# First tile of x loaded and normed by itself, and a place of its own for each stage of each tile

## The edit

One constant turn of 32 becomes a table with a number for each stage and tile, `STEPS` and `ONCE` get new numbers, tile 0 of x is loaded first under its own semaphore, and the statistics and the inverse deviations of tile 0 stand apart from those of tiles 1 to 7, which become a step `p_st`. The constants that hold the identity (`cst`) get their own semaphore, `ld_i`, too. Of the tables only the steps that start the work are shown, with those of one turn on SyncE.

```diff
-TURN = 32
+START = {
+    "a": (0, 33.6237, 65.3906, 97.3137, 129.3045, 161.3161, 193.21, 225.3569),
+    "b": (0, 32.51, 64.3792, 96.2542, 128.381, 160.2057, 192.0977, 224.0085),
+    "c": (0, 32.0204, 63.9872, 95.8056, 127.9622, 159.8157, 191.7397, 224.3572),
+    "d": (0, 31.6515, 63.7003, 95.8822, 127.7856, 159.2706, 191.9584, 298.5572),
+}
...
     "pe": {   # STEPS
-        "a_T1": 1.066, "a_q": 4.915, "a_s0": 6.975, "a_s1": 8.281, "a_s2": 9.44, "a_s3": 12.173, "a_pv0": 13.46,
-        "a_pv1": 16.116, "a_den": 16.826, "a_sp": 17.665, "a_dl": 21.246, "a_T2": 26.348, "a_ul": 28.676,
+        "a_T1": -0.0227, "a_q": 3.2439, "a_s0": 6.0817, "a_s1": 6.7331, "a_s2": 7.7602, "a_s3": 10.3162,
+        "a_pv0": 12.0913, "a_pv1": 12.1339, "a_den": 13.6532, "a_sp": 15.6132, "a_dl": 20.4427, "a_T2": 24.7281,
+        "a_ul": 26.4483, "b_us": 40.1227, "b_oh": 41.1811, "b_g0": 42.7414, "b_g1": 44.1079, "b_g2": 47.6962,
...
     "dve": {   # STEPS
-        "a_q": 3.942, "a_den": 14.092, "a_sp": 15.803, "a_dl": 19.757, "a_x1": 21.648, "b_rt": 26.34, "b_w0": 43.41,
+        "a_q": -1.0284, "a_den": 11.8313, "a_sp": 15.2535, "a_dl": 18.8772, "a_x1": 19.49, "b_rt": 25.9515,
...
     "sp": {   # STEPS
-        "b_qT": 86.293, "c_tn0": 95.952, "c_tn1": 97.947, "c_tn2": 98.049, "c_tn3": 98.543, "c_tn4": 99.685,
-        "c_tn5": 100.048, "c_tn6": 104.667, "c_tn7": 107.486, "c_tn8": 107.959, "c_tn9": 109.366, "c_tn10": 110.3,
-        "c_tn11": 114.28, "c_tn12": 120.579, "c_tn13": 121.128, "c_tn14": 122.837, "c_tn15": 127.153,
-        "d_xT": 136.006, "d_hT": 153.787, "d_st": 161.776,
+        "b_qT": 96.5623, "c_tn0": 102.2086, "c_tn1": 103.0039, "c_tn2": 106.1013, "c_tn3": 106.3206,
+        "c_tn4": 106.7338, "c_tn5": 107.0812, "c_tn6": 114.5724, "c_tn7": 115.0384, "c_tn8": 115.5244,
+        "c_tn9": 117.2607, "c_tn10": 125.0782, "c_tn11": 127.8529, "c_tn12": 128.6432, "c_tn13": 130.4062,
+        "c_tn14": 131.715, "c_tn15": 132.573, "d_xT": 144.4166, "d_hT": 163.3112, "d_st": 167.9608,
...
     "pe": {   # ONCE
-        "p_k0_0": -97.585, "p_v0_0": -46.122, "p_k1_0": -27.377, "p_v1_0": -23.154, "p_v1_1": -15.343,
-        "p_v1_2": -14.778, "p_v1_3": 8.824, "p_k1_1": 11.385, "p_k0_1": 20.826, "p_k0_2": 22.42, "p_v0_1": 24.596,
-        "p_v0_2": 25.871, "p_v0_3": 30.447, "p_k1_2": 37.914, "p_k1_3": 38.984, "p_am0": 73.597, "p_am1": 91.923,
+        "p_k0_0": -94.2162, "p_v0_0": -41.4855, "p_k1_0": -29.8001, "p_v1_0": -26.9331, "p_v1_1": -26.7023,
+        "p_v1_2": -0.567, "p_v1_3": 7.7911, "p_k1_1": 11.7314, "p_k0_1": 20.4468, "p_k0_2": 21.4752,
+        "p_v0_1": 25.6612, "p_v0_2": 29.4333, "p_v0_3": 32.0927, "p_k1_2": 37.2527, "p_k1_3": 39.6463,
...
     "dve": {   # ONCE
-        "p_v0_0": -45.419, "p_k1a0": -5.413, "p_k1b0": -0.892, "p_k1c0": 6.242, "p_k1a1": 8.914, "p_k1b1": 14.683,
-        "p_v0_1": 23.516, "p_v0_2": 32.302, "p_k1c1": 32.866, "p_v0_3": 34.859, "p_k1a2": 36.92, "p_k1b2": 36.933,
+        "p_v0_0": -68.0679, "p_st": -43.7197, "p_k1a0": -26.1319, "p_k1b0": -15.4064, "p_k1c0": 11.4495,
+        "p_k1a1": 11.6176, "p_k1b1": 22.8005, "p_v0_1": 24.196, "p_v0_2": 26.9358, "p_k1c1": 33.4364,
+        "p_v0_3": 34.1305, "p_k1a2": 35.7325, "p_k1b2": 35.9326, "p_k1c2": 35.939, "p_k1a3": 40.565,
...
 def order(engine):
-    todo = [(TURN * k + at, name, k) for name, at in STEPS[engine].items() for k in range(TILES)]
+    todo = [(START[name[0]][k] + at, name, k) for name, at in STEPS[engine].items() for k in range(TILES)]
...
+            load(xs[:, 0:1, :], a["x"][:, 0:1, :], "ld_x0")
             load(wk0, a["wk0"], "ld_k0")
             for k in range(KD):
                 load(ctxT[:, k, :], a["ctxt"][:, k, :], "ld_k0")
-            load(xs[:, 0:1, :], a["x"][:, 0:1, :], "ld_x")
             load(xs[:, 1:TILES, :], a["x"][:, 1:TILES, :], "ld_x")
...
+            def inverses(lo, hi):
+                pool.wait_ge(S["varx"], 1 + (lo > 0))
+                link(pool.tensor_tensor(rsx[:, lo:hi], vex[:, lo:hi], mhalf[:, lo:hi], ALU.pow))
+                link(pool.tensor_tensor(nmx[:, lo:hi], mvx[:, lo:hi, 0], rsx[:, lo:hi], ALU.mult))
+                pool.tensor_scalar(nmx[:, lo:hi], nmx[:, lo:hi], -1.0, 1.0, ALU.mult, ALU.mult).then_inc(S["rsx1" if lo else "rsx0"], 1)
...
                 if k == 0:
-                    pool.wait_ge(S["varx"], 1)
-                    link(pool.tensor_tensor(rsx[:, :], vex[:, :], mhalf[:, :], ALU.pow))
-                    link(pool.tensor_tensor(nmx[:, :], mvx[:, :, 0], rsx[:, :], ALU.mult))
-                    link(pool.tensor_scalar(nmx[:, :], nmx[:, :], -1.0, 1.0, ALU.mult, ALU.mult))
-                    pool.wait_ge(S["ld_c"], 16 * NLC)
-                    pool.wait_ge(S["vones"], 1)
+                    inverses(0, 1)
+                    pool.wait_ge(S["rsx0"], 1)
...
-            dve.wait_ge(S["ld_x"], 32)
-            for t in range(TILES):
-                v.bn_stats(sx6[:, t, :], xs[:, t, :]).then_inc(S["sx6"], 1)
...
+            dve.wait_ge(S["ld_x0"], 16)
+            spreads(range(1))
+
+            def others(_):
+                dve.wait_ge(S["ld_x"], 16)
+                spreads(range(1, TILES))
```

More of the change, by code:

```diff
@@ L39 @@
 LORA = 2.0
-TURN = 32
+START = {
[4 rows of a table added]
+}
 STEPS = {
     "pe": {
-        "a_T1": 1.066, "a_q": 4.915, "a_s0": 6.975, "a_s1": 8.281, "a_s2": 9.44, "a_s3": 12.173, "a_pv0": 13.46,
-        "a_pv1": 16.116, "a_den": 16.826, "a_sp": 17.665, "a_dl": 21.246, "a_T2": 26.348, "a_ul": 28.676,
[9 rows of a table removed]
[12 rows of a table added]
     },
     "act": {
[7 rows of a table removed]
[7 rows of a table added]
     },
     "dve": {
-        "a_q": 3.942, "a_den": 14.092, "a_sp": 15.803, "a_dl": 19.757, "a_x1": 21.648, "b_rt": 26.34, "b_w0": 43.41,
[5 rows of a table removed]
-        "d_hr": 136.456, "d_hv": 136.595, "d_hq": 137.065, "d_y1": 144.453,
+        "a_q": -1.0284, "a_den": 11.8313, "a_sp": 15.2535, "a_dl": 18.8772, "a_x1": 19.49, "b_rt": 25.9515,
[6 rows of a table added]
     },
     "pool": {
-        "a_xn": -20.623, "a_s0": -8.182, "a_s1": -7.357, "a_s2": -1.999, "a_s3": 0.422, "a_dl": 4.697, "a_x1": 4.765,
-        "b_rt": 14.21, "b_rw": 20.072, "b_t0": 40.843, "b_t1": 46.207, "b_t2": 50.692, "b_x2": 53.181,
-        "b_q1": 54.863, "d_d2": 104.15, "d_xq": 105.507, "d_hv": 124.518, "d_hq": 129.243,
[3 rows of a table added]
     },
     "sp": {
[3 rows of a table removed]
-        "d_xT": 136.006, "d_hT": 153.787, "d_st": 161.776,
[3 rows of a table added]
+        "c_tn14": 131.715, "c_tn15": 132.573, "d_xT": 144.4166, "d_hT": 163.3112, "d_st": 167.9608,
     },
@@ L90 @@
     "pe": {
[4 rows of a table removed]
[4 rows of a table added]
     },
     "act": {
-        "p_k0_0": -121.865, "p_v1_0": -18.655, "p_v1_1": -5.888, "p_v1_2": 2.826, "p_v1_3": 12.687, "p_k0_1": 16.885,
-        "p_k0_2": 26.401, "p_ab0": 69.287, "p_ab1": 86.308, "p_ab2": 94.084,
+        "p_k0_0": -154.1745, "p_v1_0": -11.6281, "p_v1_1": -6.3101, "p_v1_2": 0.5072, "p_v1_3": 12.9721,
+        "p_k0_1": 25.6105, "p_k0_2": 35.7685, "p_ab0": 64.6584, "p_ab1": 71.3856, "p_ab2": 94.8424,
     },
     "dve": {
[4 rows of a table removed]
[5 rows of a table added]
     },
     "pool": {
-        "p_wt": 5.86, "p_tna0": 67.768, "p_tnb0": 69.523, "p_tnc0": 71.372, "p_tna1": 78.059, "p_tnb1": 84.215,
-        "p_tnc1": 93.915, "p_wp": 94.789, "p_tna2": 94.822, "p_tnb2": 103.464, "p_tnc2": 108.393,
+        "p_st": 2.7706, "p_wt": 28.0992, "p_tna0": 68.1443, "p_tnb0": 71.4709, "p_tnc0": 72.6826, "p_tna1": 75.684,
+        "p_tnb1": 80.8523, "p_tnc1": 82.1619, "p_wp": 83.4906, "p_tna2": 84.1398, "p_tnb2": 95.5423,
+        "p_tnc2": 99.6009,
     },
     "sp": {
-        "p_k1c0": -4.078, "p_k1c1": 13.763, "p_k1c2": 34.518, "p_k1c3": 37.91, "p_vT": 53.814, "p_lt": 81.779,
-        "p_ld": 104.284,
+        "p_k1c0": -5.9645, "p_k1c1": 14.0607, "p_k1c2": 18.6947, "p_k1c3": 19.2891, "p_vT": 50.4181, "p_lt": 60.7088,
+        "p_ld": 106.5263,
     },
@@ L352, in step @@
                     for t in range(2):
+                        if u == 0:
+                            sp.wait_ge(S["kzero"], 1)
                         sp.wait_ge(S["kst"], u + 1)
@@ L432, in norm @@
                                    ALU.add).then_inc(S["xn%d" % (number + 1)], 1)
+            def inverses(lo, hi):
[3 more added lines that the diff above has]
+                pool.tensor_scalar(nmx[:, lo:hi], nmx[:, lo:hi], -1.0, 1.0, ALU.mult, ALU.mult).then_inc(S["rsx1" if lo else "rsx0"], 1)
             def xn1(k):
                 if k == 0:
-                    pool.wait_ge(S["varx"], 1)
-                    link(pool.tensor_tensor(rsx[:, :], vex[:, :], mhalf[:, :], ALU.pow))
-                    link(pool.tensor_tensor(nmx[:, :], mvx[:, :, 0], rsx[:, :], ALU.mult))
-                    link(pool.tensor_scalar(nmx[:, :], nmx[:, :], -1.0, 1.0, ALU.mult, ALU.mult))
-                    pool.wait_ge(S["ld_c"], 16 * NLC)
-                    pool.wait_ge(S["vones"], 1)
```

(34 more changed lines are left out.)

## What the kernel has to compute

```python
x = x + _L0_xattn_ref(_layernorm(x), ctx, mask, ...)  # a: attention over 256 keys of the batch, 16 heads, then a layernorm of the result
x = x + _L0_ffn_ref(_layernorm(x), ...)               # b: gated FFN, two of eight LoRA experts for each token
x = x + _L1_xattn_ref(_layernorm(x), ctx, ...)        # c: attention over all 1,024 keys, q, k, v and weights rounded to integers
x = x + _L1_ffn_ref(_layernorm(x), ...)               # d: FFN with ternary weights and 8-bit activations
```

## Where the time went without the edit

| | before |
|---|---|
| median of the runs | 590.1 us |
| the profiled execution's own time | 593.82 us |
| its span | 592.0 us |
| TensorE busy | 475.1 us (80%) |
| VectorE busy | 411.5 us (70%) |
| ScalarE busy | 277.2 us (47%) |
| GpSimd busy | 185.3 us (31%) |
| mean granted TensorE clock | 0.869 |

### One profiled run, no edit

The page is one execution under the profiler, slowest core; times in us unless marked ns, Lnnn a source line. Parts: engine busy times, 40 slices in busy tenths (PEclk is TensorE's granted clock), DMA queues, the critical chain, the costliest instruction groups (busy, mean ns, idle before and its releaser), DMA issues.

```text
span 592.0 us, 9223 instructions
## 1 busy us (share of the span) xinstructions
PE 475.1 (80%) x3342; PEld 290.5 (49%) x3350; DVE 411.5 (70%) x933; ACT 277.2 (47%) x479; POOL 185.3 (31%) x286
## 2 busy tenths in 40 slices
PE   3889786779879988998898989889988889577431
PEld 1546564546545655565465556555654455122200
DVE  0724977116674788879878987778789887878432
ACT  0321222124645555746664675547466565556200
POOL 1324205132736063605332542424142131210111
PEclk9989997769787999999999999789989899655555
DMA  8810131301464344355444645444535664775501
GB/s 309 331 37 1 37 71 35 143 18 37 75 138 90 66 83 83 80 115 95 90 90 81 114 89 90 78 80 90 106 70 106 109 111 82 139 124 106 99 4 27
DMA packets 169580, 55.16 MB, mean 93 GB/s; under 512 B 165696, under 2 KB 167104, under 8 KB 168896
## 3 DMA queue, kind: packets, MB, share of 16 engines
q1 hardware_dynamic: 168672, 53.31, 43.4%
q10 hardware_dynamic: 864, 1.26, 0.6%
HBM read 12.61 MB, written 1.05 MB: 23 GB/s over the span
## 4 chain that ended last, share of the span: by engine, by line
PE 64%; DVE 14%; ACT 9%; issue 5%; POOL 4%; DMA 3%; SPq 0%; POOLq 0%; DVEq 0%; ACTq 0%
PE fC L1172 8%; PE s L1240 7%; PE fC L1175 6%; PE fAB L1077 5%; PE s L976 5%; PE fC L1200 4%; PE fC L1209 4%; PE fAB L976 4%; PE ob L1256 3%; DVE mx L877 3%; ACT arena_c L650 3%; PE fAB L1094 3%; ACT e L619 3%; PE fAB L1123 2%; PE fAB L1286 2%
## 5 line engine op out<-in xcount | busy, mean ns | idle before, releaser
L650 ACT ACTIVATE arena_c<-s,nb,qsc 128x1024 uint16<-128x1024 f32 x128 | 153.7, 1201 | 31.3 <-DVE nb L878 29.8
L877 DVE TENSOR_REDUCE mx<-s 128x1 f32<-128x1024 f32 x128 | 156.0, 1218 | 17.8 <-PE s L1240 16.7
L1240 PE MATMUL s<-k1t,qiT 64*128 64x512 bf16 x256 | 80.0, 422 | 25.3 <-ACT arena_c L650 25.3
L461 POOL TENSOR_SCALAR e<-e,ehi 128x1024 f32<-128x1024 f32 x32 | 39.6, 1239 | 56.0 <-ACT e L619 55.4
L631 ACT ACTIVATE arena_b<-fC 128x256 f32<-128x256 f32 (+1 forms) x48 | 17.5, 365 | 78.6 <-PE fC L1175 77.9
L1175 PE MATMUL fC<-b,arena_b 128*128 128x256 f32 (+1 forms) x192 | 49.2, 380 | 5.5 <-DVE arena_b L846 5.5
L1256 PEld LDWEIGHTS ob<-v1i,arena_c 128*128 128x128 f16 x1024 | 35.5, 98 | 30.6 <-issue 24.9
L1172 PE MATMUL fC<-w,xT 128*128 128x512 f32 (+1 forms) x96 | 48.5, 632 | 0.8 <-ACT arena_b L585 0.6
L1175 PEld LDWEIGHTS fC<-b,arena_b 128*128 128x128 f32 x192 | 34.6, 194 | 29.1 <-DVE arena_b L846 14.2
L619 ACT ACTIVATE e<-fAB 128x1024 f32<-128x1024 f32 x32 | 32.7, 1023 | 31.8 <-PE fAB L1077 31.8
L1077 PE MATMUL fAB<-qbd,k0all 32*128 32x256 f32 x256 | 38.4, 417 | 11.2 <-ACT e L619 9.2
(11 more groups left out here) (203 smaller groups left out, 828.3 us busy)
## 6 DMA issues: line engine op xcount, KB each, us to landing
arena_c<-arena_c SPq DMA_TRANSPOSE x128, 3.1
w<-in_w SPq DMA_DIRECT2D x1, 1408.0 KB, 15.5
w2a<-in_w2a SPq DMA_DIRECT2D x1, 1152.0 KB, 18.3
arena_c<-in_ctxt SPq DMA_DIRECT2D x2, 512.0 KB, 7.1
arena_d<-in_wg SPq DMA_DIRECT2D x1, 1024.0 KB, 4.8
arena_d<-in_wu SPq DMA_DIRECT2D x1, 1024.0 KB, 6.9
arena_d<-in_wd SPq DMA_DIRECT2D x1, 1024.0 KB, 6.3
out_y<-xs SPq DMA_DIRECT2D x8, 128.0 KB, 1.7
```

The lines of the kernel that those rows point to most:

```text
L461: pool.tensor_scalar(e0[:, kt, 2 * pr:2 * pr + 2, :], e0[:, kt, 2 * pr:2 * pr + 2, :], ehi[:, c:c + 1], EM50, ALU.min, ALU.max).then_inc(S ...
L650: act.activation(nq[:, n % NQ, :], SB_[n % 2][:, :], ACT.Exp, scale=qsc[:, k % 2, h:h + 1], bias=nb[:, h:h + 1], accum_out=s255[:, k % 2, ...
L877: link(v.tensor_reduce(mx[:, h:h + 1], SB_[m % 2][:, :], AX.X, ALU.max, negate=True))
L1240: i = mm(SB_[m % 2][:, c * 512:(c + 1) * 512], qiT[lo:lo + 64, k % 2, h // 2, :], k1t[lo:lo + 64, h // 2, c * 512:(c + 1) * 512], start=Tr ...
```

## Forecast, written ahead of the run

The prediction took the kernel as bound by TensorE and its hand-written order. It summed -1.75 (query), -0.7 (delta) and +0.43 (later context), turns zero, to about -2.0 us: 588.0 us, range 582.5 to 593.

## Measured

Run time went up by 1.6%.

The changed kernel takes 599.29 us (median of four runs, 596.01 to 601.15) against 589.7 us of the kernel before (587.79 to 591.4): a ratio of 1.0157, with a 95% interval of 1.0096 to 1.0219. It is slower by 1.6%, about 9.6 us; 588.0 us was forecast, in a range up to 593. Executions of one kernel fall into groups up to 10 us and more apart, the longer ones at a lower granted clock, and ratios compare the shorter group alone.

The account below looks back on a forecast made before the run.

Parts of the forecast that it names:

- That norming tile 0 ahead wins nothing: Start-up: TensorE works without a gap until 23.80 us on context projections, still ordered first, so norming tile 0 early wins nothing.
- That the later context costs 0.43 us: Start-up loads: one more issue ahead of the context, whose transfer TensorE waits for, costs 0.43 us.
- That tile 1's query on VectorE would come 1.75 us sooner by going ahead of the k1 steps: VectorE start-up: query passes the last second-block k1 steps and last v0 addition, could start near 61.9 us; 1.75 us won.
- That the delta of tile 0, put ahead of a k0 projection, wins 0.7 us: TensorE start-up: passing a 2.34 us k0 projection could win 1.4 us; half kept, as a v0 projection precedes the next multiplication.
- That the turns add nothing: Turns after the start: transposes on the queue keep their neighbours, so zero was counted, with several us of doubt either way.
- The way to the other side: New places cost TensorE 0.7 us in each of seven turns, 4.9 us, ending about 593 us; slower was given 0.24.

## Afterwards

### Why the prediction was wrong

The main cause of the measured loss is the new order of the start: where the context projections and the k1 steps (VectorE's rounding and splitting of stage c's keys) stand among stage a of the first two tiles and stage b of the first. With that order undone on the four compute engines, the changed kernel went from 1.0157 of the time before to 1.0023 (interval 0.997 to 1.0077); with only that order and the new loads in place it took 1.0247 (1.0139 to 1.0355). In one trace of each, the changed kernel starts stage c of tile 0 8.17 us later than with that order undone, and its span is 8.1 us longer. The prediction looked at the right stretch and took a loss there for a gain.

**That norming tile 0 ahead wins nothing** was right. TensorE still did the context projections first, and the loads and the split norm alone measured 0.9984 (0.9932 to 1.0037).

**That the later context costs 0.43 us** was too small: tile 0's transpose starts 0.82 us later (24.62 against 23.80 us), which is small beside the loss.

**That tile 1's query on VectorE would come 1.75 us sooner by going ahead of the k1 steps** is the step that failed, and it was the largest term. It assumed that tile 1's transpose could still start near 59.75 us. TensorE's new order puts one v0 projection between tile 0's second transpose and its gate projection, where none stood before, and two more ahead of tile 1's transpose, where one stood. In the changed kernel's timeline of TensorE (start, duration, line, shapes, count, idle before):

```profile
58.24 0.44 PE L1008 MATMUL fAB<-cst,xn 128*128 128x128 f32 x2 [2.59 <-POOL xn L442]
58.51 3.27 PE L1003 MATMUL s<-arena_c 128*128 128x256 f32 x8
61.58 1.40 PE L1003 MATMUL fAB<-a13g,xT 128*128 128x264 f32 x4
62.82 3.62 PE L1003 MATMUL s<-arena_c 128*128 128x256 f32 x16
66.27 0.38 PE L1008 MATMUL fAB<-cst,xn 128*128 128x128 f32 x2
67.13 1.16 PE L1003 MATMUL fAB<-xTa,wq 128*128 128x128 f32 x8 [0.47 <-ACT xTa L602]
```

The gate projection waits for the v0 projection (58.51 to 61.58 us), the transpose of tile 1 for two more (62.82 to 66.27 us). VectorE, which had been given the query first, can do nothing meanwhile. Its timeline in the changed kernel:

```profile
64.79 0.68 DVE L744 TENSOR_TENSOR v0all<-s,rowb 128x512 f32<-128x512 f32 x1
68.32 0.88 DVE L815 SCALAR_TENSOR_TENSOR qbd<-fAB,cst 128x256 f32<-128x256 f32 x2 [2.86 <-PE fAB L1003]
```

It idles 2.86 us, although the k1 steps behind the query had their input since 57.39 us, and these then lie between the query and the first gate of tile 0 (the first product of its stage b). So the query came 4.7 us later (68.32 against 63.57 us) and the gate 9.3 us later (84.61 against 75.32 us) than in the kernel before. The prediction had moved VectorE's list forward with TensorE's list held still.

Not all of the 9.3 us is this step. The table gives three stretches on VectorE in us, from one trace of each kernel: before, with the new loads and norm alone, with these and the four moves that the prediction had priced (the delta, two v0 projections and the query), and the changed kernel. The delta is the result of tile 0's stage a.

| | before | loads alone | priced moves | changed |
|---|---|---|---|---|
| tile 0's delta reaches VectorE at | 50.20 | 55.16 | 52.79 | 52.26 |
| from there to tile 1's query | 13.37 | 13.40 | 13.47 | 16.06 |
| from the query to the first gate | 11.75 | 11.75 | 14.42 | 16.29 |

A late delta alone changes neither stretch: with the loads alone it came 5 us late. The priced moves win nothing up to the query and lose 2.7 us behind it, to the k1 steps. The whole change loses another 2.6 us ahead of the query and 1.9 us behind it, by steps that the prediction had not priced.

**What it left out: whom the moved k1 steps meet on GpSimd.** The scaling of the weights (lines 541 to 543) was moved on GpSimd too, beside the k1 steps. VectorE and GpSimd in the changed kernel:

```profile
76.08 1.53 POOL L542 TENSOR_SCALAR b<-b 128x1408 f32<-128x1408 f32 x1
76.42 1.72 DVE L768 TENSOR_TENSOR arena_d<-arena_d,kam 128x512 f32<-128x512 f32 x1
...
78.51 2.68 POOL L478 TENSOR_SCALAR e<-e,ehi 128x1024 f32<-128x1024 f32 x2
78.72 1.48 DVE L777 TENSOR_TENSOR arena_d<-arena_d,arena_c 128x512 f32<-128x512 f32 x1
```

```profile
81.50 0.69 DVE L779 TENSOR_TENSOR arena_d<-arena_d,arena_c 128x512 f32<-128x512 f32 x1
```

The same kind of step takes 0.69 us alone and 1.48 to 1.72 us beside GpSimd. The Trainium skill's page "SBUF — State Buffer", section "Who interferes with whom", says that a VectorE instruction with two SBUF inputs contends with a GpSimd instruction that reads SBUF; the trace agrees, with those two durations. The k1 steps from 74.47 to 81.50 us took 7.0 us; with the four priced moves alone, where the weights were scaled earlier, the same steps took 5.2 us. That is the 1.9 us behind the query. Ahead of it, k1 steps at 55.52 to 57.39 us run beside GpSimd's norm of tile 0, whose three steps took 2.5 us against 1.6 us with those four moves. TensorE waits 2.59 us for the norm against 1.68, and the v0 and gate projections behind it take 3.27 and 1.40 us against 1.89 and 1.05, most of it at the lower clock level (0.50 from 59 to 62 us). Both together are the 2.6 us. The kernel before has such overlaps too (1.49 us at 77.35 us), so this is a part, not the whole.

**That the delta of tile 0, put ahead of a k0 projection, wins 0.7 us** also failed. It did start without that projection before it, but at half speed: it took 3.44 to 3.65 us in all four traces with it ahead, and 1.89 us in all four with the projection first. That eats the 1.4 us that could have been won at most. TensorE's timeline in the changed kernel, the first three score groups of tile 0 and then the delta:

```profile
27.68 1.66 PE L1104 MATMUL fAB<-qbd,k0all 32*128 32x256 f32 x8 [1.15 <-DVE qbd L815]
30.55 2.08 PE L1104 MATMUL fAB<-qbd,k0all 32*128 32x256 f32 x8 [1.21 <-ACT e L636]
33.83 2.08 PE L1104 MATMUL fAB<-qbd,k0all 32*128 32x256 f32 x8 [1.21 <-ACT e L636]
...
48.57 3.65 PE L1150 MATMUL fAB<-wo,cT 128*128 128x256 f32 x8 [0.82 <-issue]
```

The score groups are slow too: the first two took 1.13 and 1.19 us before. Between 24 and 60 us the granted clock is 0.79 of full, a mix of its two levels, 1.2 and 2.4 GHz; before it was 0.91. For the score groups this is not the new order: the waits ahead of the first two, 1.15 and 1.21 us, were the same before, and with the loads alone, in the order of before, they took 1.75 and 2.08 us at a clock of 0.76. The delta reached VectorE 2.06 us late (52.26 against 50.20 us), and that lateness had arisen ahead of it: the last TensorE step before it started at 46.59 us against 44.02.

Between 60 and 140 us the clock of the changed kernel is 0.89 and then 0.67, against 0.94 and 0.72 before. At a like mean clock over the whole execution the changed kernel is some 1 to 5 us longer than the one before (spans of 594.0 us at 0.876 against 588.5 to 589.2 us at 0.875 to 0.877; of 599.2 us at 0.862 against 595.2 us at 0.863 and 597.3 and 598.3 us at 0.861). So a part of the 9.6 us is there at an equal clock; whether the new order also brought the lower clock was not separated.

**That the turns add nothing** holds within the noise: with the start of before, the new turns measured 1.0023 (0.997 to 1.0077). Inside, two opposite effects stand: they start the third tile's stage c 5.5 us sooner than the turns of before (232.58 us against 238.04 with the loads alone), and give 2.8 us of it back by the eighth tile (501.56 against 504.18 us). **The way to the other side** that was named, 0.7 us more in each turn, is about that size in this pair of traces, 0.6 us a tile, though the time from one tile to the next varies in it from 47.6 to 56.8 us. It was not what made the kernel slower.

**What stays open** is the share of each engine's list. With the start undone on TensorE and ScalarE alone, or on VectorE and GpSimd alone, three of four runs of each took 598 to 605 us and one about 590, so neither half alone is shown to be the cause. Moving only the four steps that the prediction had priced gave 585.67 to 600.59 us against 585.53 to 596.06 us before, which shows neither a gain nor a loss.

### What to carry to other kernels

In a kernel of fixed in-order lists, price a moved step by the time at which its input arrives under the new lists of all other engines: a step put forward on one engine, while its producer is put back on another, turns the steps behind it into idle time. A delay in the start can be handed on whole (8.17 us at tile 0 and 8.1 us in the span, with the new turns) or in part (10.45 us from the second tile to the sixth and 4.9 us in the span, with the turns of before), so compare where the same step of each later tile starts, and not only the end. Change the list of the start and of the turns apart, and time each: here the new start alone measured 1.0247 of the time before, and the new turns alone 1.0023.

### What the runs showed of the hardware

VectorE steps of 128x512 elements on two SBUF inputs rose from 0.69 us to 1.48 and 1.72 us while GpSimd worked on SBUF. One group of eight matmuls of tile 0's scores took 1.13 us at a granted clock of 1.00 and 2.08 us at 0.50; waits of 1.15 and 1.21 us stood ahead of the slow groups and of the fast ones, so these waits alone did not decide the clock. The eight matmuls of tile 0's delta ran at half speed (3.44 to 3.65 us) in four of four traces in which it followed waits of TensorE, and at full speed (1.89 us) in four of four in which a projection ran right ahead of it. Behind waits of 2.59 us for tile 0's norm the next v0 projection took 3.27 and 3.33 us in two kernels, behind waits of 1.68 and 1.69 us it took 1.89 us in two others.
